# q passes through DRAM in rows of 2 KB, and two stores of x move to the front of the DMA queue

## What was changed

The DRAM tile gets another layout, `[2, 2, D, 4, QUARTER]`, in which a row of one part of q is 2 KB without gaps. The store is cut into four, one for each quarter of the columns, of pieces of 512 bytes. The loads become five: three of 64 partitions and two of 32, of whole rows. The waits count accordingly. SyncE issues the copies of x of entries 0 and 1 before its loop, once the load of entry 1 has landed, and GpSimd issues the accumulating DMA of `hid` of entry 0 after `low_hidden(1)`, ahead of its last setup operations.

```diff
-        q_kept = nc.dram_tensor("q_kept", [2, 4, D, 2, QUARTER], F16, kind="Internal").ap()
+        q_kept = nc.dram_tensor("q_kept", [2, 2, D, 4, QUARTER], F16, kind="Internal").ap()
...
                 if b >= 3:
-                    sp.wait_ge(q_moved, 8 * 16 * (b - 2))
-                sp.dma_start(kept.rearrange("j d a n -> (j d) a n"), q_parts[:, b % 2, :, :]).then_inc(q_stored, 16)
+                    sp.wait_ge(q_moved, 5 * 16 * (b - 2))
+                for j in range(4):
+                    sp.dma_start(kept[:, :, j, :].rearrange("a d n -> d a n"),
+                                 q_parts[j * D:(j + 1) * D, b % 2, :, :]).then_inc(q_stored, 16)
                 if b >= 3:
                     sp.wait_ge(energy_done, T * (b - 1))
-                sp.wait_ge(q_stored, 16 * b)
-                for tile, parts in ((q_mov, (0, 0, 1, 1)), (q_sta, (0, 1, 0, 1))):
-                    for group, part in enumerate(parts):
-                        sp.dma_start(tile[group * D:(group + 1) * D, b % 2, :].rearrange("d (j n) -> d j n", j=4),
-                                     kept[:, :, part, :].rearrange("j d n -> d j n")).then_inc(q_moved, 16)
+                sp.wait_ge(q_stored, 4 * 16 * b)
+                both = kept.rearrange("a d j n -> (a d) (j n)")
+                for tile, group, rows in ((q_mov, 0, slice(0, 2 * D)), (q_mov, 2, slice(0, 2 * D)),
+                                          (q_sta, 0, slice(0, 2 * D)), (q_sta, 2, slice(D, 2 * D)),
+                                          (q_sta, 3, slice(0, D))):
+                    part = both[rows, :]
+                    sp.dma_start(tile[group * D:group * D + part.shape[0], b % 2, :], part).then_inc(q_moved, 16)
...
+            sp.wait_ge(x_in[1], 16)
+            copy_x(0)
+            copy_x(1)
             for c in range(B + 1):
                 if has(c + 1):
                     move_q(c + 1)
-                if c == 0:
-                    copy_x(0)
-                    copy_x(1)
...
-                    pe.wait_ge(q_moved, 8 * 16 * b)
+                    pe.wait_ge(q_moved, 5 * 16 * b)
...
-                    act.wait_ge(q_stored, 16 * (b - 2))
+                    act.wait_ge(q_stored, 4 * 16 * (b - 2))
...
             low_hidden(1)
+            add_hidden(0)
             pool.wait_ge(limit_step, 4)
...
             layer_norm(2)
-            add_hidden(0)
             add_hidden(1)
```

## The computation

```python
h = jnp.maximum(_layernorm(x, axis=-1), 0.0)          # x: (128, 128, 1024), 16 entries per core
# inside the block, x is h; B, C, N = 16, 128, 1024; wq is (32, 128); wv = wt = adj
x_q = jnp.einsum('dc,bcn->bnd', wq, x)
x_k = jnp.einsum('dc,bcn->bdn', wq, x)
energy = jnp.einsum('bnd,bdm->bnm', x_q, x_k)
attn = jax.nn.softmax(energy, axis=-1)
attn = attn / (EPS + attn.sum(axis=1, keepdims=True))
x_v = jnp.einsum('dc,bcn->bdn', wv, x) + bv[None, :, None]
x_r = jnp.einsum('bdn,bnm->bdm', x_v, attn)
t = jnp.einsum('dc,bcn->bdn', wt, x - x_r) + bt[None, :, None]
t = (t - bn_mean[None, :, None]) * jax.lax.rsqrt(bn_var + BN_EPS)[None, :, None]
t = t * gamma[None, :, None] + beta[None, :, None]
block = x + jax.nn.relu(t)
# the result: the layer's input + block
```

## Baseline

| | |
|---|---|
| time, median of 3 runs (lowest to highest) | 374.58 us (372.19 to 375.07) |
| time of the profiled execution | 374.17 us |
| its span on the slowest core, core 0 (all cores) | 372.4 us (367.7 to 372.4) |
| busy on core 0: PE / ACT / POOL / DVE | 338.1 (91%) / 315.0 (85%) / 298.2 (80%) / 288.3 (77%) us |
| DMA packets, moved, mean rate | 29134, 43.12 MB, 116 GB/s |
| packets under 512 B / under 2 KB / under 8 KB | 3232 / 21024 / 29088 |
| DMA `q_kept<-q_parts`: x15, 128.0 KB each, median to landing | 2.6 us |
| DMA `q_mov<-q_kept`, `q_sta<-q_kept`: x60 each, 64.0 KB each, median to landing | 4.4 and 3.9 us |

### One profiled run, no edit

How to read it: one execution, slowest core, us unless ns; L and a number is a source line. 1 busy time by engine, 2 the same in 40 slices (tenths; PEclk the granted TensorE clock), 3 DMA queues, 4 the chain that set the end, 5 groups by cost and what they waited for, 6 DMA issues and landing times.

```text
span 372.4 us, 9533 instructions; the slowest of 8 cores (367.7 to 372.4 us)
## 1 busy us (share of the span) xinstructions
PE 338.1 (91%) x3729; PEld 285.1 (77%) x3729; DVE 288.3 (77%) x662; ACT 315.0 (85%) x563; POOL 298.2 (80%) x255
## 2 busy tenths in 40 slices
PE   6643289999989999999999999999999899999995
PEld 2312268887888888888888888888888788898994
DVE  4996058889887988889898989888888788878511
ACT  3671289999998999999999999999998999979723
POOL 3444098898998999898999999999999899977701
PEclk9896769999999999999999999999999999999999
DMA  5316746474846668474758485676748181232131
GB/s 126 115 43 197 171 77 166 68 128 127 150 132 108 187 79 218 73 175 107 132 128 145 141 124 176 92 208 79 206 78 176 18 147 27 49 80 29 33 59 56
DMA packets 29134, 43.12 MB, mean 116 GB/s; under 512 B 3232, under 2 KB 21024, under 8 KB 29088
## 3 DMA queue, kind: packets, MB, share of 16 engines
q0 software_dynamic: 4320, 15.73, 29.8%
q1 hardware_dynamic: 24624, 26.68, 24.5%
q10 hardware_dynamic: 144, 0.09, 0.1%
HBM read 16.40 MB, written 26.08 MB: 114 GB/s over the span
## 4 chain that ended last, share of the span: by engine, by line
PE 63%; DMA 14%; DVE 7%; ACT 6%; SPq 5%; issue 3%; POOL 2%; ACTq 0%; DVEq 0%; POOLq 0%
PE zpsums L391 20%; PE energy L360 11%; PE zpsums L387 7%; PE zpsums L389 7%; PE zpsums L388 7%; SPq L313 5%; DMA q_sta<-q_kept 4%; DMA q_kept<-q_parts 3%; DMA out_y<-hid 3%; DVE energy L584 3%; PE bank_a L454 3%; DMA out_y<-act_t 2%; ACT wide L804 2%; PE bank_a L446 2%; PE bank_b L438 1%
## 5 line engine op out<-in xcount | busy, mean ns | idle before, releaser
L584 DVE TENSOR_SCALAR_CACHE_REDUCE energy<-energy,nbeta 128x1024 f32<-128x1024 f32 x126 | 161.7, 1284 | 35.4 <-PE energy L360 35.4
L998 POOL TENSOR_TENSOR prob_pair<-wide,prob_pair 128x1024 bf16<-128x1024 f32 x75 | 159.4, 2138 | 10.6 <-ACT prob_pair L816 7.8
L387 PE MATMUL zpsums<-ut_hi,prob_pair 128*128 128x129 f16 x595 | 108.9, 222 | 3.4 <-issue 3.4
L388 PE MATMUL zpsums<-ut_lo,prob_pair 128*128 128x129 bf16 x595 | 108.9, 219 | 0.0
L389 PE MATMUL zpsums<-ut_hi,prob_pair 128*128 128x129 f16 x595 | 108.9, 220 | 0.0
L391 PE MATMUL zpsums<-ut,prob 128*128 128x129 f32 x762 | 108.3, 277 | 0.0
L391 PEld LDWEIGHTS zpsums<-ut,prob 128*128 128x128 f32 x762 | 100.5, 191 | 9.9
L360 PE MATMUL energy<-q_mov,q_sta 128*128 128x512 f16 x252 | 77.3, 391 | 19.8 <-DMA q_sta<-q_kept 8.1
L804 ACT ACTIVATE wide<-energy,nbias_up 128x1024 f32<-128x1024 f32 x75 | 83.5, 1113 | 8.5 <-DVE nbias_up L589 8.0
L816 ACT ACTIVATE prob_pair<-wide 128x1024 f16<-128x1024 f32 x60 | 63.6, 1061 | 0.1
L387 PEld LDWEIGHTS zpsums<-ut_hi,prob_pair 128*128 128x128 f16 x595 | 57.9, 97 | 6.6 <-issue 4.8
(11 more groups left out here) (169 smaller groups left out, 515.7 us busy)
## 6 DMA issues: line engine op xcount, KB each, us to landing
x_sb<-in_x SPq DMA_DIRECT2D x15, 512.0 KB, 5.7
out_y<-x_sb SPq DMA_DIRECT2D x15, 512.0 KB, 6.3
out_y<-hid POOLq DMA_DIRECT2D x15, 512.0 KB, 5.9
out_y<-act_t POOLq DMA_DIRECT2D x15, 512.0 KB, 6.4
q_mov<-q_kept SPq DMA_DIRECT2D x60, 64.0 KB, 4.4
q_sta<-q_kept SPq DMA_DIRECT2D x60, 64.0 KB, 3.9
q_kept<-q_parts SPq DMA_DIRECT2D x15, 128.0 KB, 2.6
x_sb<-in_x SPq DMA_DIRECT2D x2, 256.0 KB, 3.7
```

The lines of the kernel that those rows point to most:

```text
L387: pe.matmul(z, hi, ut_hi[:, b % 2, n, :], start=(n == first), stop=False)
L388: pe.matmul(z, hi, ut_lo[:, b % 2, n, :], start=False, stop=False)
L584: lowest = dve.tensor_scalar(e_block(b, k)[:, :], e_block(b, k)[:, :], nbeta[:, :], None, ALU.mult, ALU.min, accum_out=nbias[:, k:k + 1])
L998: pool.tensor_tensor(prob_lo(b, n), wide[:, n, :], prob_hi(b, n), ALU.subtract).then_inc(pool_lo_done, 1)
```

## Timing with the edit

New time over old: 0.9872, so faster.

The changed kernel took 368.96 us (median of 4 runs, 367.56 to 370.4) where the kernel before took 374.06 us. The ratio is 0.9872 with a 95% interval of 0.9846 to 0.9898: faster by 1.3%, some 5 us, and not by the 12 us forecast. In the profiled execution the slowest core is core 5 with 367.9 us; the others lie between 359.8 and 366.4 us.

The account below looks back on a forecast made before the run. TensorE was taken to set the pace after the start (222.07 of 226 us busy). 374.6 - 11 (start) - 1 (move of q) = 362.6 us, less half a microsecond for the low clock: 362 us, range 357.5 to 367.

Parts of the forecast that it names:

- The start: Start of the kernel: earlier copies of x and DMA of `hid` let TensorE go on at 36 to 37 us; 11 us gained.
- The half microsecond counted for a shorter stretch at the low clock: TensorE at the start: a shorter gap may spare some of its low-clock stretch, taken as half a microsecond of gain.
- the term for the move of q: Move of q in each stage: 1.5 us less issuing of loads, 1 us more for stores, fewer packets; 1 us gained overall.
- The other side: Later stages: store pieces and early accumulating DMA collide with q's loads, 0.8 us lost in each of 15, about 375 us.

## Looking back

### Why the prediction was right about the start and wrong about the time

I had forecast 362 us, with a range of 357.5 to 367; the kernel took 368.96 us.

**The start was right.** Two stores of x had stood behind q's first move. The prediction said that ScalarE's wait of 13.35 us for a buffer would vanish, that TensorE would gain less, since its own energies and aggregations come first, and that 11 us would stay. With the early start alone and q moved as before, the kernel took 363.51 us, 0.9737 of the time before: 10.3 us gained. Its third store of q went out at 60.0 to 64.3 us on the eight cores, against 70.4 to 73.6 before. In the changed kernel TensorE went on at 38.48 us against a forecast 36 to 37 and 47.65 before. The gain stayed, as forecast, because TensorE paces the stages behind it. The half microsecond counted for a shorter stretch at the low clock was not priced by any run.

**The step that failed is the term for the move of q.** The prediction counted 1 us of gain: three loads fewer, three stores more, fewer packets, a chain nearly always hidden. The new move alone, with the old start, made the kernel slower, at 1.0158 of the time before (5.9 us). Together with the early start it gave back 0.9872 - 0.9737 = 0.0135 of 374 us, 5.0 us. The term had the wrong sign and five times the size. Its ledger was a little off: the loads' issuing fell by about 1.1 us (3.9 to 2.8 in quiet stages) and not by 1.5, and the stores' rose by 1.4 and not by 1. But what broke the term is that it took the chain for hidden by a mean and priced the stores by SyncE's time alone, not by what stands in the DMA engines when the last of them arrives.

**The main cause is that SyncE needs 1.75 us and more to issue four stores where one took 0.33 us, so that the last store can fall behind the accumulating DMA of `act_t`, which GpSimd issues 1.7 us after the first store.** In a quiet stage the last store's pieces start just before the first of `act_t`, and the loads of q begin 3.1 us after the first store. If the stores are held up by a microsecond or so, the last 64 pieces or more start only behind the first of `act_t`; in the move counted piece by piece none of them started for 2.5 us. The loads then begin 5.9 to 7.9 us after the first store. That happened in 17 of 96 moves. On the slowest core two of three such moves made TensorE wait, 6.6 us in all, and then work for a few microseconds at half its clock; the stage with a wait of 4.3 us was 5.4 us longer than its neighbours. Two runs show the cause from two sides. With two stores in place of four, the same 512-byte pieces, the same layout and the same five loads, the kernel took 364.14 us, and no move from the third entry on needed more than 4.3 us from first store to first load. These two stores seem to have used fewer DMA engines as well, so this run clears the pieces, the layout and the loads, and does not by itself prove the issue time. With four stores, but next to none of `act_t` to move, it took 362.64 us and no such move needed more than 5.3 us: the packets of `act_t` are needed for the loss. That the lateness of the last store is the other half is read from the order of the pieces in the trace.

**The other side was named, but priced as an average.** The prediction's own counter-case had the stores and q's loads collide with accumulating DMAs, at 0.8 us in each of 15 stages, up to 375 us. The collision was real; the distribution was not an average. Most stages of a core lost nothing or a few tenths, and one to three lost between 0.5 and 5.4 us each, because the loss begins where the slack ends. The 1.7 us of waits for q in the kernel before already (two of them) said that the slack was near zero in some stage. And the time is that of the slowest core: spans were 359.8 to 367.9 us, and on the slowest core two stages lost 5.4 and 3.6 us.

**What brings the delay that starts it is only likely.** In 17 of the 18 moves with 60 or more pieces of the stores behind `act_t` a fetch of 16 KB of instructions fell into the stores, against 16 of the other 78; the fetches come in entries 3, 4, 10 and 11 on every core, and there are all the late moves. A fetch alone is not enough: with two stores one began in the first 2 us of 36 of the 96 moves (32 by that count in the changed kernel), and none was late. No run took a fetch away, so its part is argued, not shown.

**The new layout gained nothing even without the late stores.** With two stores and the new layout the kernel was no faster than with the old move of q (0.9746 and 0.9737, intervals overlapping), though packets had fallen from 29134 to 18693. With the early start and the old move TensorE waited for q at most 1.5 us a core behind 50 us, so there was next to nothing to gain. What the longer rows of the loads are worth where that chain is not hidden, no run here shows.

An attempt to cure it by letting GpSimd wait for the stores failed: 396.83 us. The long landings went, but GpSimd waited in every stage, and ScalarE waited for the landing of `act_t`, up to 3.5 us at a time.

### What to carry to other kernels

Count a split transfer by when its last piece is issued, and lay that beside the other DMAs that are due then: four issues of 0.4 us each put the last one close to the start of a large accumulating DMA, and where it was late it waited for nearly all of it. A hidden chain has a cliff, so read its slack stage by stage and core by core and ask what one late microsecond costs, not what the mean is; a median landing time of 1.8 us said nothing of it. When a change has two parts, price them apart: here one was worth 10 us and the other took 5 back.

### What the runs showed of the hardware

- Store pieces of one queue didn't interleave with the eight 4096 B pieces that another queue had on each engine: in the move counted above (core 5, 213.0 to 215.5 us) none of them started for 2.5 us.
- The trace shows 16 packets of 4 bytes for a store of 32 partitions and 4 for one of the two stores of 128 partitions, written with the four column blocks as the outer dimension; the two together had 6 to 8 pieces under way at once at most, the four stores 12 to 20.
- A standstill of TensorE of 4.3 us was followed by a stretch at a granted clock of 0.50, and the stage was 5.4 us longer; even one of 2.3 us, from 221.2 to 223.5 us on core 5, had its stretch:

```profile
223.00:225.00 2.00, 1.50 (x7) 1.30 (x8) 0.66 (x1) 1.04 (x2) 1.59 (x2) 0.69 0.89 354
225.00:227.00 2.00, 2.00 (x18) 1.93 (x18) 1.30 (x4) 0.00 (x0) 1.55 (x3) 0.50 0.10 39
```

  But the length of the wait doesn't settle it: core 4 stood still for 2.95 us and went on at full clock.

```profile
219.88 0.60 PE L364 MATMUL energy<-q_mov,q_sta 128*128 128x512 f16 x2 [2.95 <-DMA q_sta<-q_kept]
...
220.00:222.00 2.00, 2.00 (x24) 1.80 (x23) 1.44 (x4) 0.00 (x0) 1.88 (x2) 1.00 0.47 193
```

- Issue time isn't fixed: SyncE took 1.75 us for four stores in quiet stages and up to 3.34 us in the stages with an instruction fetch, and 1.16 us for two stores of 128 partitions, more than half of the 1.75 us for four of 32.
